# First layer's experts sorted by token on the chip, in place of every expert for every token

## What was changed

The hidden features of the shared expert (6 chunks) go through the old path, for each sequence, 24 chunks in all. The routed experts get another one:

- During the attention's first stage, 23 blocks of 256 rows in HBM are filled with zeros, and the gate and up weights are laid out in HBM anew, by expert.
- While the shared chunks run, TensorE transposes x to tokens on partitions (64 transposes of 128x128), two small matmuls and a chain of small VectorE operations count the tokens of each expert and give every token two slots, and GpSimd scatters the rows with 32 indirect transfers. Experts begin at multiples of 256 slots; there are always 23 blocks.
- Then 23 blocks are done in 46 halves of 128 tokens. The block's weights (128x4352 float32) are fetched by an expert number read at run time, and ScalarE and VectorE split them. A half transposes its tokens, has 24 matmuls of 128x128 by 128x352 for gate and up with tokens stationary, three transposes, and 9 matmuls of 128x128 by 128x512 for down. Its rows are stored in HBM.
- At the end 32 indirect transfers fetch two rows for each token. ScalarE and VectorE weight and add them, 64 transposes bring them back, and the four residuals and layer norms follow, with no chunk of another sequence beside them.

The diff, cut to its core (the routing's small operations and the views of SBUF are left out, as are the shared chunks, which do as before but for the factor of the routing weights):

```diff
...
+EC = E * FE // P
+SC = NC0 - EC
+BLK = 2 * P
+NBLK = (2 * NTOK - E) // BLK + E
+NH = 2 * NBLK
+WGU = 2 * KT * FE
+FT = FE - 2 * P
+WALL = WGU + 3 * D
...
+        w_exp = scratch("w_exp", (E, P, WGU))
+        x_scr = scratch("x_scr", (NBLK * BLK, D))
+        o_scr = scratch("o_scr", (NBLK * BLK, D))
...
+        XT = view(8192, 8192, "p (t c) -> p t c", t=NTOK // P)
+        wraw = [view(at, WALL) for at in (16896, 34560)]
...
+        def prepare_sync(sp, part):
+            if part < 3:
+                for k in range(8 * part, min(8 * part + 8, NBLK)):
+                    sp.dma_start(x_scr[BLK * k:BLK * k + BLK].rearrange("(p r) c -> p r c", p=P),
+                                 LT[:, 3].unsqueeze(1).broadcast_to([P, 2, D])).then_inc(s["zr_out"], 16)
+            for e in range(2 * part, 2 * part + 2):
+                f = FE * e
+                while f < FE * (e + 1):
+                    n = min(P - f % P, FE * (e + 1) - f)
+                    to = w_exp[e].rearrange("p (q f) -> p q f", f=FE)[:, :, f - FE * e:f - FE * e + n]
+                    at = a["gu0"][f // P][:, 0:2 * D].rearrange("p (q m) -> p q m", m=P)[:, :, f % P:f % P + n]
+                    sp.dma_start(to, at).then_inc(s["rl_out"], 16)
+                    f += n
...
+            def weights(k):
+                u = k % 2
+                if k >= 2:
+                    wait(sp, "wl_ok", 4 * (k - 1))
+                e = sp.value_load(eid_i[0:1, k:k + 1], min_val=0, max_val=E - 1)
+                sp.dma_start(wraw[u][:, 0:WGU], w_exp[ds(e, 1)].rearrange("o p w -> p (o w)")).then_inc(s[f"w_in{u}"], 16)
+                sp.dma_start(wraw[u][:, WGU:WGU + 2 * D].rearrange("p (j d) -> p j d", j=2),
+                             dn_exp[ds(e, 1), 0:2 * P].rearrange("o (j p) d -> p (o j) d", p=P)).then_inc(s[f"w_in{u}"], 16)
+                sp.dma_start(wraw[u][0:FT, WGU + 2 * D:WALL],
+                             dn_exp[ds(e, 1), 2 * P:FE].rearrange("o p d -> p (o d)")).then_inc(s[f"w_in{u}"], 16)
+            def tokens(k):
+                u = k % 2
+                if k >= 2:
+                    wait(sp, "bx_mm", 2 * (k - 1))
+                sp.dma_start(xr[:, u], x_scr[BLK * k:BLK * k + BLK].rearrange("(r p) c -> p r c", p=P)).then_inc(s[f"xr_in{u}"], 16)
+            def store(k):
+                wait(sp, "bo_ok", 2 * k + 2)
+                sp.dma_start(o_scr[BLK * k:BLK * k + BLK].rearrange("(r p) c -> p r c", p=P), ob[:, k % 2]).then_inc(s[f"oo_out{k % 2}"], 16)
+            for n in range(B * SC):
+                shared(n)
+                if n == 14:
+                    sp.wait_ge(s["rl_out"], 16 * NPIECE)
+                    wait(sp, "sl_ok", 2)
+                    weights(0)
+                if n == 20:
+                    sp.wait_ge(s["sc_out"], 16 * 2 * NT)
+                    sp.wait_ge(s["f_u"], 3 * SC)
+                    tokens(0)
+            sp.wait_ge(s["f_du"], B * SC)
+            weights(1)
+            tokens(1)
+            for k in range(NBLK):
+                if k + 2 < NBLK:
+                    weights(k + 2)
+                    tokens(k + 2)
+                if k:
+                    store(k - 1)
+            store(NBLK - 1)
...
+            wait(pool, "sl_ok", 1)
+            for t in range(NT):
+                wait(pool, "xt_ok", t + 1)
+                for i in range(2):
+                    at = bass.IndirectOffsetOnAxis(ap=slot_i[:, i * NT + t:i * NT + t + 1], axis=0)
+                    nc.gpsimd.indirect_dma_start(out=x_scr, out_offset=at, in_=XT[:, t], in_offset=None).then_inc(s["sc_out"], 16)
+            wait(pool, "oo_out0", 16 * ((NBLK + 1) // 2))
+            wait(pool, "oo_out1", 16 * (NBLK // 2))
+            for b in range(B):
+                if b >= 2:
+                    wait(pool, "cm_ok", 4 * (b - 1))
+                for t in range(4):
+                    for i in range(2):
+                        c = i * NT + 4 * b + t
+                        at = bass.IndirectOffsetOnAxis(ap=slot_i[:, c:c + 1], axis=0)
+                        nc.gpsimd.indirect_dma_start(out=G[:, b % 2, t, i], out_offset=None, in_=o_scr,
+                                                     in_offset=at).then_inc(s[f"gt_in{b % 2}"], 16)
...
+            def tile_out(t):
+                wait(act, "xt_mm", t + 1)
+                cp(XT[:, t], psum[:, 7]).then_inc(s["xt_ok"], 1)
+            def hi(k, j):
+                u = k % 2
+                if j == 0:
+                    wait(act, f"w_in{u}", 48 * (k // 2 + 1))
+                if k == 0 and j == 0:
+                    act.wait_ge(s["sc_out"], 16 * 2 * NT)
+                if k >= 2 and j in (0, 2):
+                    wait(act, ("bu_mm", None, "bd_mm")[j], 2 * (k - 1))
+                p, c0, c1 = piece[j]
+                cp(whi[u][0:p, c0:c1], wraw[u][0:p, c0:c1]).then_inc(s["wh_ok"], 1)
+            def tokens_hi(h):
+                wait(act, "bx_mm", h + 1)
+                if h >= 2:
+                    wait(act, "bu_mm", h - 1)
+                cp(xbh[:, h % 2].rearrange("p k t -> p (k t)"), psum[:, 6]).then_inc(s["bxh_ok"], 1)
+            def silu_b(h):
+                wait(act, "bg_mm", h + 1)
+                if h >= 2:
+                    wait(act, "ba_ok", h - 1)
+                nc.scalar.activation(hsil[:, h % 2], psum[:, G_BANK[h % 2], 0:FE], ACT.Silu).then_inc(s["bs_ok"], 1)
+            def act_hi(h):
+                wait(act, "bt_mm", h + 1)
+                if h >= 2:
+                    wait(act, "bd_mm", h - 1)
+                cp(ath[:, h % 2], psum[:, 7, 0:384]).then_inc(s["bah_ok"], 1)
+            def rows_out(h):
+                k = h // 2
+                wait(act, "bd_mm", h + 1)
+                if k >= 2 and h % 2 == 0:
+                    wait(act, f"oo_out{k % 2}", 16 * (k // 2))
+                cp(ob[:, k % 2, h % 2], psum[:, 2 + h % 2]).then_inc(s["bo_ok"], 1)
+            for n in range(B * SC):
+                silu(n)
+                for t in (3 * n, 3 * n + 1):
+                    if t < NT:
+                        tile_out(t)
+                round_h(n)
+                if 3 * n + 2 < NT:
+                    tile_out(3 * n + 2)
+                if n % SC == 2 and n // SC + 1 < B:
+                    round_x(n // SC + 1)
+                if n >= B * SC - 4:
+                    hi(0, n - B * SC + 4)
+            tokens_hi(0)
+            for h in range(NH):
+                nx = h // 2 + 1
+                silu_b(h)
+                if h:
+                    act_hi(h - 1)
+                if nx < NBLK:
+                    hi(nx, 2 * (h % 2))
+                if h + 1 < NH:
+                    tokens_hi(h + 1)
+                if nx < NBLK:
+                    hi(nx, 2 * (h % 2) + 1)
+                if h:
+                    rows_out(h - 1)
+            act_hi(NH - 1)
+            rows_out(NH - 1)
+            for b in range(B):
+                act.wait_ge(s[f"gt_in{b % 2}"], 128 * (b // 2 + 1))
+                for t in range(4):
+                    if b >= 2 and t == 0:
+                        act.wait_ge(s["y_mm"], B + b - 1)
+                    nc.scalar.activation(ytk[:, b % 2, t], G[:, b % 2, t, 0], ACT.Identity,
+                                         scale=wtop[:, 0, 4 * b + t:4 * b + t + 1]).then_inc(s["cm_a"], 1)
+                ln_act(act, B + b)
...
+            def add_shared(b):
+                xb = x[:, :, b * T:(b + 1) * T]
+                wait(dve, "sh_mm", b + 1)
+                v.tensor_tensor(xb, xb, psum[:, 0:4], ALU.add).then_inc(s["sx_ok"], 1)
+            def lo(k, j):
+                u = k % 2
+                wait(dve, "wh_ok", 4 * k + j + 1)
+                p, c0, c1 = piece[j]
+                v.tensor_tensor(wlo[u][0:p, c0:c1], wraw[u][0:p, c0:c1], whi[u][0:p, c0:c1].bitcast(F32),
+                                ALU.subtract).then_inc(s["wl_ok"], 1)
+            def tokens_lo(h):
+                wait(dve, "bxh_ok", h + 1)
+                if h >= 2:
+                    wait(dve, "bu_mm", h - 1)
+                v.tensor_tensor(xbl[:, h % 2].rearrange("p k t -> p (k t)"), psum[:, 6],
+                                xbh[:, h % 2].rearrange("p k t -> p (k t)").bitcast(F32), ALU.subtract).then_inc(s["bxl_ok"], 1)
+            def act_lo(h):
+                wait(dve, "bah_ok", h + 1)
+                if h >= 2:
+                    wait(dve, "bd_mm", h - 1)
+                v.tensor_tensor(atl[:, h % 2], psum[:, 7, 0:384], ath[:, h % 2].bitcast(F32), ALU.subtract).then_inc(s["bal_ok"], 1)
+            def act_b(h):
+                wait(dve, "bs_ok", h + 1)
+                wait(dve, "bu_mm", h + 1)
+                if h >= 2:
+                    wait(dve, "bt_mm", h - 1)
+                v.tensor_tensor(hact[:, h % 2, 0:FE], hsil[:, h % 2], psum[:, U_BANK[h % 2], 0:FE], ALU.mult).then_inc(s["ba_ok"], 1)
+            split_gu(0)
+            split_dn(0)
+            for n in range(B * SC):
+                if n + 1 < B * SC:
```

(193 more changed lines are left out.)

345 lines of the change are left out of this document (164 added, 181 removed).

## What the kernel has to compute

```python
T = B * S                                     # 2048 tokens
logits = x @ gate_weight.T
scores = jax.nn.softmax(logits, axis=-1)
topk_w, topk_idx = jax.lax.top_k(scores, TOP_K)          # TOP_K = 2
combine = jnp.zeros((T, E), x.dtype).at[jnp.arange(T)[:, None], topk_idx].add(topk_w)
gu = jnp.einsum('th,efh->tef', x, gate_up_weights)       # E = 8, F = 352
act = jax.nn.silu(gu[..., :F]) * gu[..., F:]
y = jnp.einsum('tef,te,ehf->th', act, combine, down_weights)
sgu = x @ shared_gate_up.T
sact = jax.nn.silu(sgu[:, :Fs]) * sgu[:, Fs:]            # Fs = 704
y = y + sact @ shared_down.T
```

## Where the time went without the edit

| | value |
|---|---|
| time, median of 3 runs | 4037.12 us (4032.93 to 4038.38) |
| the profiled execution's own time | 4034.86 us |
| its span in the trace | 4033.1 us |
| mean granted TensorE clock | 0.918 of full speed |
| TensorE (PE) busy | 3243.1 us, 80% of the span |
| VectorE (DVE) busy | 2412.1 us, 60% |
| ScalarE (ACT) busy | 1269.2 us, 31% |
| GpSimd (POOL) busy | 1224.0 us, 30% |
| HBM read, written | 299.08 MB, 21.23 MB |

### Its profile

The page is one execution under the profiler, slowest core; times in us unless marked ns, Lnnn a source line. Parts: engine busy times, 40 slices in busy tenths (PEclk is TensorE's granted clock), DMA queues, the critical chain, the costliest instruction groups (busy, mean ns, idle before and its releaser), DMA issues.

```text
span 4033.1 us, 35626 instructions
## 1 busy us (share of the span) xinstructions
PE 3243.1 (80%) x12201; PEld 1963.3 (49%) x12238; DVE 2412.1 (60%) x2430; ACT 1269.2 (31%) x1742; POOL 1224.0 (30%) x654
## 2 busy tenths in 40 slices
PE   6888238885899999999998477678688777769997
PEld 2336226662467777777775122233233223347775
DVE  3554657765644443434443599989999999562212
ACT  3341000001222232322222455444445433313333
POOL 0003313321022222222221255445545455111111
PEclk8889679997899999999999799799899899989998
DMA  2108410004122223232230254444344445500000
GB/s 84 42 21 60 44 42 0 0 0 165 46 91 93 93 88 98 81 99 88 90 95 33 76 140 133 116 130 136 105 140 136 115 126 146 193 0 11 0 11 21
DMA packets 191089, 321.59 MB, mean 80 GB/s; under 512 B 75280, under 2 KB 77328, under 8 KB 188304
## 3 DMA queue, kind: packets, MB, share of 16 engines
q1 hardware_dynamic: 190128, 307.77, 28.0%
q10 hardware_dynamic: 864, 12.58, 0.7%
HBM read 299.08 MB, written 21.23 MB: 79 GB/s over the span
## 4 chain that ended last, share of the span: by engine, by line
PE 53%; DVE 25%; issue 11%; ACT 6%; DMA 3%; POOL 1%; SPq 1%; PEldq 0%; PEld 0%; DVEq 0%; POOLq 0%; ACTq 0%
DVE arena L826 11%; PE psum L993 5%; PE psum L994 5%; PE psum L995 5%; DVE arena L833 5%; PE psum L1586 4%; PE psum L1202 3%; PE psum L1203 3%; PE psum L1007 3%; PE psum L1008 2%; PE psum L1009 2%; PE psum L1045 2%; PE psum L1690 2%; DVE tmpA L1520 2%; PE psum L1684 2%
## 5 line engine op out<-in xcount | busy, mean ns | idle before, releaser
L463 POOL TENSOR_TENSOR arena<-arena 128x1024 f32<-128x1024 f32 x256 | 630.4, 2464 | 669.0 <-DVE arena L833 391.3
L1100 PE MATMUL psum<-arena,cst 128*128 128x512 f32 x1024 | 547.7, 666 | 295.5 <-DVE arena L833 261.5
L826 DVE TENSOR_TENSOR_SCAN arena<-psum,arena 128x512 f32<-128x512 f32 x512 | 595.8, 1203 | 32.2 <-POOL arena L463 22.3
L585 ACT ACTIVATE psum<-arena,negA 128x512 f32<-128x512 f32 x512 | 351.3, 690 | 646.6 <-DVE arena L826 646.2
L1100 PEld LDWEIGHTS psum<-arena,cst 128*128 128x128 f32 x1024 | 193.6, 205 | 635.7 <-DVE arena L833 400.0
L1280 POOL TENSOR_TENSOR arena<-arena,cst 128x1024 f32<-128x1024 f32 x96 | 199.2, 2090 | 685.7 <-DMA v_tok<-arena 353.7
L446 POOL TENSOR_TENSOR arena<-arena 128x512 f32<-128x512 f32 x112 | 144.5, 1290 | 836.1 <-ACT arena L498 836.1
L833 DVE TENSOR_TENSOR arena<-arena 128x1024 f32<-128x1024 f32 x256 | 369.7, 1445 | 0.0
L739 DVE CAST r<-arena 128x512 fp32r<-128x512 f32 x112 | 47.8, 427 | 535.7 <-PE psum L1009 535.7
L993 PE MATMUL psum<-r 128*128 128x512 f32 x896 | 350.0, 391 | 8.0 <-DVE r L733 6.8
L994 PE MATMUL psum<-r 128*128 128x512 f32 x896 | 349.1, 390 | 0.0
(11 more groups left out here) (223 smaller groups left out, 5468.4 us busy)
## 6 DMA issues: line engine op xcount, KB each, us to landing
arena<-bc_scr SPq DMA_DIRECT2D x256, 512.0 KB, 4.8
arena<-in_gu SPq DMA_DIRECT2D x112, 576.0 KB, 3.7
arena<-in_dn SPq DMA_DIRECT2D x112, 256.0 KB, 2.6
arena<-in_inw SPq DMA_DIRECT2D x32, 512.0 KB, 4.5
arena<-in_outw SPq DMA_DIRECT2D x16, 512.0 KB, 5.9
arena<-in_gu ACTq DMA_DIRECT2D x4, 2048.0 KB, 26.5
arena<-in_x SPq DMA_DIRECT2D x4, 1024.0 KB, 15.4
g_scr<-arena SPq DMA_DIRECT2D x4, 1024.0 KB, 4.0
```

The lines of the kernel that those rows point to most:

```text
L463: nc.gpsimd.tensor_tensor(dB[:, k % 4], du[:, j:j + 2], BC[:, k % RING, 0].unsqueeze(1).broadcast_to([P, 2, T]), ALU.mult).then_inc(s["db_ ...
L585: nc.scalar.activation(psum[:, 2 + t], dt[:, b % 2, j + t], ACT.Exp, scale=negA2[:, at:at + 1]).then_inc(s["da_ok"], 1)
L826: v.tensor_tensor_scan(dB[:, k % 4, t], psum[:, 2 + t], dB[:, k % 4, t], 0.0, ALU.mult, ALU.add).then_inc(s["sc"], 1)
L1100: ins = mm(psum[:, t], ident, dB[:, k % 4, t], start=(n == 0), stop=(n == NS - 1))
```

## On the chip

The edit saved 10.0% of the run time.

The kernel after takes 3633.6 us (median of 4 runs, 3627.66 to 3638.59) against 4037.6 us: a ratio of 0.9003, 95% interval 0.8992 to 0.9014. That is 404 us less.

What follows compares the result with a forecast made beforehand. TensorE was taken to bound the changed stage: shared chunks 225 + routed halves with their start 395 + end 100 = 720 us, 342 us less; with 10 us more in the first stage, 3705 us, range 3625 to 3810.

Steps and rivals of the forecast that it cites:

- Main cause: Changed stage: TensorE bounds it, 1062 us for 112 chunks; the new stage takes 720 us, 342 us less.
- The price of a half: Routed halves: 7 to 7.7 us of TensorE work each, taken as 8.3 us; 46 halves make 380 us.
- The transposes: Routed half on TensorE: 7 transposes take 1 to 1.7 us.
- the waits: Routed halves: waits between the engines come on top of 7 to 7.7 us, so 8.3 us a half.
- The width of the matmuls: Routed half: cost goes by columns, 24 matmuls of 352 columns at 0.237 x 352/512 each, 3.9 us.
- The shared chunks and the start: Start of the new stage: 24 shared chunks with 64 transposes and small waits about 225 us, then 15 us to start the halves.
- The scatters: Beside the shared chunks: the scatters should fit there, with no time of their own.
- The end: After the halves: last store and first eight fetches about 20 us, then four sequences at about 20 us each, 100 us.
- The first stage: Ahead of the changed stage: the zero fill and new layout in HBM may cost 10 us.

## Review

### Why the prediction was right in direction, and which of its terms missed

The forecast was 3705 us, in a range of 3625 to 3810; it came out at 3633.6, near the low end. It expected 332 us of gain and 404 came. Two of its errors go against each other, and that is luck: with the end at the 100 us that it was given, the time would have been about 3606 us, below the range.

- **Main cause: right.** The prediction said that TensorE bounds the stage and that the change takes matmul work away from it. Before, every token went through every expert: 112 chunks of 9.03 us are 1011 us of a stage of 1066.6. With 48 of these chunks left out the old kernel itself took 3604.6 us, 9.08 us less for each. After, the routed experts take 46 halves of 128 tokens at 6.69 us, with TensorE busy 306 of 307 us, and the stage takes 664.1 us. With three of 23 blocks left out the new kernel took 3592.9 us, 40.7 us less, which is again their six halves times 6.69 us. Only the end, 127 us, is not TensorE's: it is busy for 58.5 of them.
- **The price of a half: mis-sized, and the largest miss.** The prediction found 7 to 7.7 us of matmuls and took 8.3 us, with fetches and waits between engines on top. Measured are 6.69 us with no gap. Two things were off. The transposes were priced at up to 0.25 us, from the recorded 1.01 us of one short row of four after idle time; among other matmuls four of them take 0.35 us, start to start, and a half has 0.11 us left for each of its seven beside its other matmuls. And the waits did not come: fetches and casts of the next block lie beside the matmuls of this one. The one exception is an idle time of 8.8 us in front of the second half, for the second block's weights. The halves took 312 us (307.4 us and the first one's gate and up, about 4.5), against a forecast of 380: 68 us less. With the third product left out of the routed halves (8 of 24 and 3 of 9 matmuls) the kernel took 3564.9 us, 69 us less of a possible 91. Most halves then took 4.99 us instead of 4.72, because the next gate waited for the chain from transposed tokens through ScalarE's cast and VectorE's subtraction, and a few waited longer, behind the weights. The next limit is at about 5 us a half.
- **The width of the matmuls: right.** A matmul of 352 columns was priced by its columns, 0.163 us, and costs 0.160 us, although its weight load is recorded at 190 ns. The Trainium skill, page "TensorE: Matmul & The Clock Gate", section "Back-to-back issue gap", gives N/2.4 + 2.5 ns as the gap of a single matmul, and about 131 ns at 512 columns for a stream of weight loads and matmuls. An estimate by the first is 149 and 216 ns for 352 and 512 columns. The trace, which is such a stream, has 160 and 227 to 232 ns, within 8% of the first and far from 131 ns; the measurement decides. The same page, section "Step-by-step: what each phase is for", says that weight loads are pulled ahead of running matmuls; the trace agrees, with loads recorded at 190 ns hidden behind steps of 160.
- **The shared chunks and the start: a little high.** 225 us for the shared chunks and 15 us to start the halves were forecast. From the first matmul to the second routed half it was 229.5 us, or 225 us without the first half's gate and up, so 15 us less; the 8.8 us in front of the second half are in it. The scatters were expected to fit beside the chunks: GpSimd issued all 32 between 1155.8 and 1200.9 us, and the first routed matmul came at 1337.2.
- **The end: mis-sized the other way.** 100 us were forecast for the last store, the fetches and four sequences one after another; 127.2 were measured. The first 20 us were right (19.7 from the last routed matmul to the first transposes). A sequence was taken at 20 us and took 27.4, but for the first with 25.0, since ScalarE weights the next sequence's rows only after the root of this one, and VectorE scales this one ahead of the next residual: all stands in one chain. With only that order changed the kernel took 3608.4 us, a sequence 20.3 us and the end 18.8 us less. The other cause is the clock. TensorE works in short bursts there with idle time between, and its granted clock is 0.68 over the end, between its levels of 1.2 and 2.4 GHz: eight matmuls of the mean take 5.4 to 5.8 us, where 3.6 to 3.7 us stand in the traces with small matmuls put in ahead of them. Small matmuls in the gaps brought the clock to 0.87 there and the later sequences to 25.4, 23.7 and 23.9 us, but the whole kernel to 3627.5 us only, not clear of noise. The two causes are not apart: with the order changed the clock rose too, to 0.74, and TensorE's same work in the end took 52.1 us instead of 58.5.
- **The first stage: mis-sized, if at all.** 10 us were taken for the zero fill and the new layout. The traces have 1.3 us, but the start of the changed stage differs by 6 us between traces with the same work ahead of it, so the cost is not told apart from nothing.

The ledger: the halves came out 68 us below the forecast, the start 15 and the first stage 9 below, the end 27 above. That is 65 of the 71 us between 3705 and 3633.6; 4 us more are that the stage before was taken to end at 2181.9 us, while the next one's first matmul stands at 2186.3.

What the new form gives away is known as well. Three of 23 blocks are empty for these inputs and cost 40.7 us. Before, the layer norms of all sequences but the last were woven into the chunks, and 23.3 us stood alone at the end; now 127.2 us stand alone, 104 us more.

### To carry to other kernels

In a stage that one engine fills without gaps, work left out was worth its full time here, and new work on other engines and on DMA was free while it stayed under that engine's. Check it against the engine's time for one piece, as here 4 us of work on ScalarE and on VectorE against 6.7 us for a half, and 3.2 MB of transfers against 13.4 us for a block. Check the chain through one piece too: with a third of the matmuls left out it held most halves 0.27 us above what TensorE's own work was worked out to need. Then price what the new form exposes: padding, the way in, and above all what was woven into the old loop and now stands alone at the end, as a chain in which each engine's order counts. Price a short instruction by the step of a long row of them, not by one short row's duration.

### What the hardware showed that was not expected

- While GpSimd's indirect fetches were under way, TensorE began its instructions late: small bf16 matmuls with nothing to wait for that the profile shows started mostly 1.4 us and up to 2.8 us apart instead of 0.11 us, from 1674 to 1697 us, and the first transposes behind 150 of them came 39.0 us after the last routed matmul instead of 19.7. The routed halves show no such gaps, and no indirect transfer runs there. That the fetches are the cause was not tested, nor by what way they would act.
- The fetches' own cost was small: 1.25 us to issue one transfer of 128 rows of 2 KB, and 3.7 us from the issue of the last of eight to its data. The Trainium skill, page "DMA: Bandwidth & Descriptors", section "Anatomy of one DMA — SWDGE (gpsimd) path", gives about 2.0 us plus the bytes by 436 GB/s for a transfer from GpSimd, by which an estimate for 256 KB is 2.6 us. The trace has 3.7 us, with seven others ahead of it.
- DMA moved 217 GB/s through the routed halves of the kernel after, beside a TensorE that was busy 99% of the time, and 285 GB/s with the third product left out, beside one that was busy 95%.
- The shared chunks, which are the same in all these kernels, took 209.8 us in one trace and 216.2 in another, up to the first routed matmul. While the scatters run and just behind them, the longer one has VectorE and ScalarE waiting 9.7 and 11.4 us for a releaser that the profile names only as remote, and TensorE idle for 2.1 and 3.2 us; the shorter one has waits of at most 2.9 and 6.5 us there, and TensorE idle for 0.4 us at most. What sets it stays open.
